# Four graph layers in one kernel: the order of passes in products of split data, and where TensorE waits for the low part

**Trace summary.** The page is one execution under the profiler, slowest core; times in us unless marked ns, Lnnn a source line. Parts: engine busy times, 40 slices in busy tenths (PEclk is TensorE's granted clock), DMA queues, the critical chain, the costliest instruction groups (busy, mean ns, idle before and its releaser), DMA issues. The chain is left out here.

```text
span 1361.3 us, 39402 instructions
## 1 busy us (share of the span) xinstructions
PE 1268.1 (93%) x13786; PEld 1170.9 (86%) x13786; DVE 1115.4 (82%) x2781; ACT 882.2 (65%) x2695; POOL 558.6 (41%) x507
## 2 busy tenths in 40 slices
PE   7887999999999999999999999999999999998876
PEld 5676889999898999998989999999899999998764
DVE  6357788888988888889888888898888888986764
ACT  3445766766677667766776767667767676676532
POOL 3223444444434444444344444443444444433320
PEclk9899999999999999999999999999999999999989
DMA  7111111111111111110111111111111111010000
GB/s 191 32 31 29 29 42 37 32 32 41 29 40 42 42 35 34 31 42 27 42 42 42 34 35 31 42 27 42 42 42 31 38 31 42 27 43 20 21 13 16
DMA packets 58767, 51.99 MB, mean 38 GB/s; under 512 B 4625, under 2 KB 58449, under 8 KB 58737
## 3 DMA queue, kind: packets, MB, share of 16 engines
q1 hardware_dynamic: 58242, 50.88, 13.1%
q0 software_dynamic: 496, 0.73, 0.3%
HBM read 39.01 MB, written 8.39 MB: 35 GB/s over the span
## 5 line engine op out<-in xcount | busy, mean ns | idle before, releaser
L541 POOL TENSOR_TENSOR heads_lo<-work,heads_hi 128x512 fp32r<-128x512 f32 x128 | 169.3, 1333 | 193.8 <-ACT heads_hi L686 193.4
L897 DVE TENSOR_SCALAR work<-work 128x256 f32<-128x256 f32 x256 | 167.8, 706 | 4.7 <-ACT work L694 2.7
L1139 PE MATMUL psum<-share,w_heads_hi 128*128 128x256 f32 x512 | 157.7, 308 | 6.7 <-DVE share L945 4.2
L1139 PE MATMUL psum<-w_out_hi,heads_hi 128*128 128x258 f32 x512 | 150.3, 294 | 3.7 <-POOL heads_lo L541 3.7
L1140 PE MATMUL psum<-w_out_lo,heads_hi 128*128 128x258 f32 x512 | 145.1, 283 | 0.0
L1141 PE MATMUL psum<-w_out_hi,heads_lo 128*128 128x258 f32 x512 | 144.5, 282 | 0.0
L1140 PE MATMUL psum<-share,w_heads_hi 128*128 128x256 f32 x512 | 144.5, 282 | 0.0
L1141 PE MATMUL psum<-share,w_heads_lo 128*128 128x256 f32 x512 | 144.5, 282 | 0.0
L677 ACT ACTIVATE work<-psum 128x512 f32<-128x512 f32 x128 | 76.0, 594 | 73.4 <-PE psum L1141 73.4
L883 DVE BATCH_NORM_STATS2 work<-work 128x6 f32<-128x256 f32 x320 | 119.1, 414 | 3.2
L692 ACT ACTIVATE work<-work,eps 128x2 f32<-128x2 f32 x160 | 46.5, 291 | 98.9 <-DVE work L888 98.9
(11 more groups left out here) (211 smaller groups left out, 4547.8 us busy)
## 6 DMA issues: line engine op xcount, KB each, us to landing
work<-x_dram SPq DMA_DIRECT2D x64, 256.0 KB, 2.8
work<-xT_dram SPq DMA_DIRECT2D x32, 256.0 KB, 2.7
x_swapped<-x_dram SPq DMA_DIRECT2D x64, 128.0 KB, 3.0
out_dram<-work SPq DMA_DIRECT2D x32, 256.0 KB, 2.2
qkv<-qkv SPq DMA_DIRECT2D x64, 64.0 KB, 2.1
work<-w_heads_dram SPq DMA_DIRECT2D x4, 256.0 KB, 4.0
qkv<-w_out_dram SPq DMA_DIRECT2D x1, 1024.0 KB, 8.6
work<-w_dram SPq DMA_DIRECT2D x2, 256.0 KB, 5.0
```

Of the source, the lines that this page charges most:

```text
L541: po.tensor_tensor(ht[1][:, C * h:C * h + C, :], hf[h % 2], ht[0][:, C * h:C * h + C, :].bitcast(F32), ALU.subtract).then_inc(ht_lo, 1)
L897: add[t](ve.tensor_scalar(dst[:, t, :], src[:, t, :], mv[:, t, 0:1], rs[:, t, 0:1], ALU.subtract, ALU.mult))
L1139: te.matmul(out, lhs[0], rhs[0], start=start, stop=False)
```

**Old kernel.**

| what | value |
|---|---|
| time, median of 3 runs | 1363.51 us (1361.19 to 1364.71) |
| profiled execution: own time | 1363.11 us |
| profiled execution: span | 1361.3 us |
| TensorE matmul busy | 1268.1 us (93%), 13786 instructions |
| TensorE weight load busy | 1170.9 us (86%), 13786 instructions |
| VectorE, ScalarE, GpSimd busy | 1115.4, 882.2, 558.6 us |
| granted TensorE clock, mean | 0.99 |
| TensorE busy in 0 to 110 us | 88.67 us |
| TensorE busy in 110 to 1240 us | 1086.90 us |
| TensorE busy in 1240 to 1362 us | 92.57 us |
| TensorE waits for mj_lo | 0.9 us, once |
| TensorE waits for o_lo | 0.4 us, once |

**Reference program.**

```python
# layer 0: 4 attention heads, then one attention over their concatenation, then a feed-forward
h   = elu(gat_heads(x, adj, W_heads, a_heads))     # 4 heads, 256 -> 256 each
out = elu(gat_heads(concat(h), adj, W_out, a_out)) # 1024 -> 256
y   = relu(out @ w1 + b1) @ w2 + b2 + out          # then layer norm with gamma, beta
# layer 1: dot-product attention with 8 heads
q, k, v = h @ Wq.T + bq, h @ Wk.T + bk, h @ Wv.T + bv
out = softmax(mask(q k^T / sqrt(32))) @ v @ Wo.T + bo
# layer 2: messages
out = deg * (x @ Wi.T + b) + adj @ (x @ Wj.T)
# layer 3: graph attention with 128 features, concatenated with its own h
x = layernorm(x + layer(x))                        # after each of the four
```

**Change tried.**

`mm2` and `mm2x` run the two passes that need only the high part of the activation. The products of `rest`, `dots`, `last` and of the helper `rows` run these passes for both halves of the contraction, and then the pass with the low part. The wait for the high part stands ahead of the first, that for the low part ahead of the first low pass. In `heads` the wait for all four banks of z falls away; the `acquire` of a head's own bank, which was there before, waits for the release of the last z bank of the same parity (two of the four heads read each parity). The feed-forward keeps `mm3`. The order strings and the other engines are unchanged.

```diff
+            def mm2(out, w, x, start):
+                te.matmul(out, w[0], x, start=start, stop=False)
+                te.matmul(out, w[1], x, start=False, stop=False)
+            def mm2x(out, x, w, start):
+                te.matmul(out, x, w[0], start=start, stop=False)
+                te.matmul(out, x, w[1], start=False, stop=False)
 # heads
-                for u in (3, 4, 5, 6):
-                    RA.evacuated(pe, g, u)
 # rest
-                    for k in range(H0 * C):
-                        if t == 0 and k % C == 0:
-                            pe.wait_ge(ht_lo, 4 * g + k // C + 1)
-                        last = mm3(RB.bank(u)[:, 0:D + 2], [ht[s][:, k, t * P:t * P + P] for s in range(2)],
-                                   [wo[s][:, k, :] for s in range(2)], k == 0, k == H0 * C - 1)
-                        if k == 3:
+                    o = RB.bank(u)[:, 0:D + 2]
+                    for h in range(H0):
+                        if t == 0:
+                            pe.wait_ge(ht_hi, 4 * g + h + 1)
+                        for k in range(C * h, C * h + C):
+                            mm2x(o, ht[0][:, k, t * P:t * P + P], [wo[s][:, k, :] for s in range(2)], k == 0)
+                        if t == 0:
+                            pe.wait_ge(ht_lo, 4 * g + h + 1)
+                        for k in range(C * h, C * h + C):
+                            last = te.matmul(o, ht[1][:, k, t * P:t * P + P], wo[0][:, k, :], start=False, stop=k == H0 * C - 1)
+                        if h == 1:
                             yield
 # rows
-            def rows(ring, g, u, x, w, n):
+            def rows(ring, g, u, x, w, n, low=None):
                 ring.acquire(pe, g, u)
                 for t in range(T):
+                    o = ring.bank(u)[:, t * n:t * n + n]
                     for c in range(C):
-                        last = mm3(...)
+                        mm2x(o, x[:, 0, c, t * P:t * P + P], [w[s][:, c, :] for s in range(2)], c == 0)
+                    if low is not None and t == 0:
+                        ring.evacuated(pe, g, low)
+                    for c in range(C):
+                        last = te.matmul(o, x[:, 1, c, t * P:t * P + P], w[0][:, c, :], start=False, stop=c == C - 1)
 # dots: keys and queries
-                RC.evacuated(pe, g, 0)
+                pe.wait_ge(xt1_hi, g + 1)
...
+                            mm2(o, [wp[s][:, m, c, oc * P:oc * P + P] for s in range(2)], xt1[:, 0, c, :], c == 0)
+                        if u == 1 and oc == 0:
+                            RC.evacuated(pe, g, 0)
+                        for c in range(C):
+                            last = te.matmul(o, wp[0][:, m, c, oc * P:oc * P + P], xt1[:, 1, c, :], start=False, stop=c == C - 1)
 # dots: output projection
-                for c in range(C):
-                    RC.evacuated(pe, g, 8 + c)
+                pe.wait_ge(o_hi, C * g + C)
...
+                        mm2x(o, o1[0][:, c, t * P:t * P + P], [wp[s][:, 3, c, :] for s in range(2)], c == 0)
+                    if t == 0:
+                        RC.evacuated(pe, g, 9)
+                    for c in range(C):
+                        last = te.matmul(o, o1[1][:, c, t * P:t * P + P], wp[0][:, 3, c, :], start=False, stop=c == C - 1)
 # last
-                RD.evacuated(pe, g, 0)
-                rows(RD, g, 1, xt2, [wm[s][:, 1] for s in range(2)], D)
+                pe.wait_ge(xt2_hi, g + 1)
+                rows(RD, g, 1, xt2, [wm[s][:, 1] for s in range(2)], D, 0)
...
-                RD.evacuated(pe, g, 1)
+                pe.wait_ge(mj_hi, g + 1)
                 RD.acquire(pe, g, 3)
                 for s in range(2):
+                    if s == 1:
+                        RD.evacuated(pe, g, 1)
                     last = te.matmul(RD.bank(3), adj_t[:, :], mj[s][:, :, :].rearrange("p t n -> p (t n)"), ...)
```

More of the change, by code:

```diff
@@ L1315, in cols @@
                 ring.filled(last, u)
-            def rows(ring, g, u, x, w, n):
+            def rows(ring, g, u, x, w, n, low=None):
                 ring.acquire(pe, g, u)
                 for t in range(T):
+                    o = ring.bank(u)[:, t * n:t * n + n]
                     for c in range(C):
-                        last = mm3(ring.bank(u)[:, t * n:t * n + n], [x[:, s, c, t * P:t * P + P] for s in range(2)],
-                                   [w[s][:, c, :] for s in range(2)], c == 0, c == C - 1)
+                        mm2x(o, x[:, 0, c, t * P:t * P + P], [w[s][:, c, :] for s in range(2)], c == 0)
[3 more added lines that the diff above has]
+                        last = te.matmul(o, x[:, 1, c, t * P:t * P + P], w[0][:, c, :], start=False, stop=c == C - 1)
                 ring.filled(last, u)
@@ L1335, in dots @@
                     for oc in range(C):
+                        o = RC.bank(u)[:, oc * G:oc * G + G]
                         for c in range(C):
-                            last = mm3(RC.bank(u)[:, oc * G:oc * G + G], [wp[s][:, m, c, oc * P:oc * P + P] for s in range(2)],
-                                       [xt1[:, s, c, :] for s in range(2)], c == 0, c == C - 1)
+                            mm2(o, [wp[s][:, m, c, oc * P:oc * P + P] for s in range(2)], xt1[:, 0, c, :], c == 0)
[3 more added lines that the diff above has]
+                            last = te.matmul(o, wp[0][:, m, c, oc * P:oc * P + P], xt1[:, 1, c, :], start=False, stop=c == C - 1)
                     RC.filled(last, u)
@@ L1401, in dots @@
                     pe.wait_ge(last_dots, 4)
-                for c in range(C):
-                    RC.evacuated(pe, g, 8 + c)
+                pe.wait_ge(o_hi, C * g + C)
                 RC.acquire(pe, g, 10)
                 for t in range(T):
+                    o = RC.bank(10)[:, t * D:t * D + D]
                     for c in range(C):
-                        last = mm3(RC.bank(10)[:, t * D:t * D + D], [o1[s][:, c, t * P:t * P + P] for s in range(2)],
-                                   [wp[s][:, 3, c, :] for s in range(2)], c == 0, c == C - 1)
+                        mm2x(o, o1[0][:, c, t * P:t * P + P], [wp[s][:, 3, c, :] for s in range(2)], c == 0)
[3 more added lines that the diff above has]
+                        last = te.matmul(o, o1[1][:, c, t * P:t * P + P], wp[0][:, 3, c, :], start=False, stop=c == C - 1)
                 RC.filled(last, 10)
```

**Estimate beforehand.** The prediction took TensorE to bound the middle of the kernel; 1363.5 us less 4.0 us of shorter waits plus 1.0 us for added wait points gave about 1360.5 us, range 1355 to 1364.5 us.

**After the run.** New time over old: 0.9963, so close to no change.

| what | before | after |
|---|---|---|
| time, median of 6 runs | 1363.45 us (1361.19 to 1364.78) | 1357.94 us (1356.94 to 1359.05) |
| ratio | | 0.9963 (95%: 0.9951 to 0.9975) |
| profiled execution, own time and span | 1363.11, 1361.3 us | 1357.34, 1355.5 us |
| TensorE matmul busy | 1268.1 us | 1266.5 us |
| VectorE busy | 1115.4 us | 1114.0 us |

A forecast was written before the change was run, and what follows sets the result against it.

The forecast's parts named there:

- the likeliest case it named: Whole kernel: a time within 0.3% of the kernel before, given a chance of 0.56.
- no wait on a low part outside the feed-forward that recurs in every iteration: Loop: the three waits to gain from, 9.2 us in all, lie only where the pipeline fills, drains or changes over.
- added wait points: Groups of products: three or four net over 32 groups, about 0.01 us each when already satisfied, about 1 us slower.
- the prediction spoke of one: Loop: TensorE's one regular wait is the feed-forward's for its hidden tile's low part, 27.1 us over 28 iterations, left alone.
- The feared 26 us of stops at every new wait point: Strongest opposite case: eight new wait points in 32 groups stop the queue 0.1 us each, 1389 us; slower by over 0.3%: 0.08.
- 2.2 us at the out projection's wait for heads_lo: Out projection, in fill, drain or changeover: 2.2 us gained of 3.7 us waited in five occurrences.
- 1.3 us at the heads' wait for their input z: Heads, in fill, drain or changeover: 1.3 us gained of 4.2 us waited in three occurrences for the low half of z.
- 0.5 us at the transposed input: A product of the transposed input, in fill, drain or changeover: 0.5 us gained of one wait of 1.3 us.

The follow-up runs named there:

- a second measurement: The full change run again without edit, beside the kernel before on one chip: 1357.07 us against 1361.56 us, ratio 0.9968 (0.9955 to 0.9981).

**Why the prediction was near in fill and drain, and wrong about the loop.**

The main cause of the 5.5 us: TensorE no longer holds up a whole product for the low part of its input, which VectorE or GpSimd writes, and in the heads for all four banks of z. With the new order of passes and every wait left in its old place, the kernel took 1.0013 (1.0003 to 1.0023) of the time, so the gain is that of the waits. In the loop they gave 2.3 us net: an iteration, from a product of one group to the same product of the next, fell from 38.950 to 38.867 us, 28 times. The wait that cost time there was that of layer 1's output projection for o_lo, the low part of the attention's output. The rest, some 2 to 3 us by medians, lies where the pipeline fills and drains; part of it may be the clock's. The loop's part was not foreseen. The prediction said 1360.5 us, and 1357.9 us were measured; its range of 1355 to 1364.5 us held it, but the likeliest case it named, a change within 0.3%, was not what came (0.37% lower).

**The loop was the step that failed.** The prediction read the list of waits, found no wait on a low part outside the feed-forward that recurs in every iteration, and put the loop at 1 us slower by added wait points. In fact two such waits recurred in every iteration. The output projection's first weight load came 0.05 us behind the end of o_lo, and that of layer 2's first message product 0.13 us behind the end of the low half of its transposed input xt2. Neither counted as idle time of the matmuls, since the record of the product ahead ends later than the wait does. To this fits what the Trainium skill states in Perfetto Trace Analysis, Per-instruction lifecycle: the wait for a semaphore lies outside the window that the profiler reports for an instruction. The trace agrees: the wait of about 0.1 us stands in no row of the matmuls' waits. The weight loads gave a sign: the message product's load stood idle for 0.57 us before it, released by "issue", in the kernel before, and for 0.24 us after. The list also had a second regular wait, where the prediction spoke of one: the heads' attention waits for ScalarE, 9.3 us in 31 occurrences. It is not for a low part, and it was 9.3 us after the change too.

**Both waits had to go together.** VectorE runs from o_lo to the low half of xt2 in 9.3 us, of which it is idle for 0.1 us, before and after the change. So it can hold TensorE at both ends of that stretch. In the kernel before, only the first of the two waits cost time, 0.11 us an iteration: the second pass of the message product started 0.98 us behind the start of the two matmuls ahead of it, before and after the change. With only the output projection's wait moved, an iteration took 38.963 us: the second pass then started 1.09 us behind those two, so the 0.11 us came back at the message product. With everything but that projection changed, it took 38.996 us. With these two products alone changed, it took 38.833 us, and the kernel 0.9974 (0.9965 to 0.9983) of the time before. The message product was not changed alone.

**The cost was near in size, by luck, and put down to the wrong thing.** The prediction took 1 us for the added wait points. With the passes in the new order but every wait left in its old place, an iteration took 38.980 us, 0.03 us more, which is 0.8 us over the loop. The two parts alone beat the full change in the loop by 38.833 to 38.867 us, so the rest of the change costs about 1 us there. Most of such a cost is thus paid without any added wait point. Why an order with the same number of matmuls takes longer, the runs don't show. The feared 26 us of stops at every new wait point did not come.

**Fill and drain came near as a sum, but not term by term.** Predicted were 2.2 us at the out projection's wait for heads_lo, the low part of the heads' output, 1.3 us at the heads' wait for their input z and 0.5 us at the transposed input, 4.0 us in all. The waits shrank by 1.5, 3.3 and 1.0 us. Of the 3.3 us at z, 2.0 us came back at other waits (1.2 us at the transposes of the scores, 0.8 us at the feed-forward's wait for the low part of its hidden tile); with that wait alone removed, the kernel took 0.9997 (0.9988 to 1.0006) of the time. The medians, 5.5 us and in a second measurement 4.5 us lower, leave about 3 and 2 us for fill and drain beside the loop's 2.3. With everything but the output projection changed, the medians show no gain (0.9998, 0.9989 to 1.0007); with a loop 1.3 us longer that leaves about 1 us. The sum is thus known only roughly.

**The clock hid and lent some of it.** In the profiles of the kernel before and after, fill and drain differ by 5.8 - 2.3 = 3.5 us. But the stretches at the lower of TensorE's two levels (1.2 and 2.4 GHz) lie differently in them. The windows of the profile before, where the first heads run and where the last layer's product runs (PEclk is the granted clock):

```profile
38.00:41.00 3.00, 2.83 (x15) 2.59 (x15) 0.19 (x1) 0.01 (x1) 0.00 (x0) 0.62 0.45 145
```

```profile
1347.00:1350.00 3.00, 2.21 (x14) 1.54 (x14) 0.00 (x0) 1.10 (x3) 0.00 (x0) 1.00 0.00 0
```

and the same two places after the change:

```profile
38.00:41.00 3.00, 3.00 (x25) 2.83 (x23) 0.99 (x4) 0.60 (x1) 0.00 (x0) 1.00 0.42 143
```

```profile
1341.00:1344.00 3.00, 2.49 (x10) 2.11 (x10) 0.00 (x0) 0.90 (x3) 0.00 (x0) 0.61 0.00 0
```

The first number pair is the stretch, then come busy times, and the third number from the end is the mean clock in it. In the stretch of the first heads it was 0.62 before, partly at the lower level, and 1.00 after: from its first to its 24th matmul the product took 2.76 instead of 3.66 us, 0.9 us less. The rise came at 37.8 us of the changed kernel, ahead of its first changed product at 38.0 us, so the change did not cause it. In the drain it was the other way round: the eight products of the last layer took 1.98 us at a clock of 0.61 instead of 1.16 us at 1.00. These two places nearly cancel, but the fill as a whole is less certain. The third group's product with w_att (the logits), in the kernel before, in the full change and with the output projection alone changed:

```profile
92.90 0.95 PE L1184 MATMUL psum<-w_att,work 128*128 128x8 f32 x8
```

```profile
89.58 0.95 PE L1194 MATMUL psum<-w_att,work 128*128 128x8 f32 x8
```

```profile
89.87 0.95 PE L1194 MATMUL psum<-w_att,work 128*128 128x8 f32 x8
```

With the output projection alone changed, the first such projection comes at 125.8 us, so nothing ahead of 89.87 us differs from the kernel before. Yet it is there 3.0 us earlier, at a mean clock of 0.93 in its first 72 us against 0.88; the full change is 3.3 us earlier, at 0.91. So these two profiles don't show how much of the fill's gain is that of the shorter waits.

**What to carry to other kernels.**

A list of waits by idle time of the matmuls misses a wait that is shorter than the overlap of two records. To find it, take the time of one iteration from two starts of the same product, and compare the start of a product's weight load with the end of what it reads. Then look at the product's second pass, for such a wait can still cost next to nothing. Where one engine runs without a break from one such point to the next, as VectorE did here, moving one wait can move the time to the next: try both together, and leave the products that don't wait in their old order.

**What the runs showed of the hardware.**

The time of one and the same kernel followed the mean granted clock of the run: 1359.05 us at 0.995 and 1365.11 us at 0.987, 6 us apart, more than the whole change is worth. The loop kept its length in that: with the full change an iteration took 38.867 us in a profile at 0.990 and 38.865 us in one at 0.993. Medians of a few runs can thus differ by a microsecond or two with the clock: the kernel with all but the output projection changed had 0.9998 of the time by its runs, but was 2 to 3 us faster at equal clock. Below half a per cent, look at the mean clock beside the medians, and read the loop from the trace. Whether a change of this kind shifts the clock itself, these runs don't show.
